# Moving the last attention's key and value preparation into earlier stages, and splitting a scatter-add chain in two

### Which function is being tuned?

```
x = x + xattn0(layernorm(x), ctx, mask)   # 16 heads of 8
x = x + ffn0(layernorm(x))                # 8 experts, top 2, at most 320 tokens each
x = x + xattn1(ctx, layernorm(x))         # exponential features, 16 heads
x = x + ffn1(layernorm(x))                # 16 experts, each takes its best 128 tokens, plus a shared one
x = x + xattn2(layernorm(x), ctx)         # 16 heads of 8, clipped softmax
x = x + ffn2(layernorm(x))                # 16 experts, dense sum with gates, plus a shared one
x = x + xattn3(layernorm(x), ctx)         # 16 heads of 64
x = x + ffn3(layernorm(x))                # 8 experts, top 1

# xattn3, the one whose preparation is moved
Q = einsum('bsm,hmd->bhsd', xn, Wq);  K = einsum('bsm,hmd->bhsd', ctx, Wk);  V = einsum('bsm,hmd->bhsd', ctx, Wv)
A = softmax(Q @ K^T / sqrt(64));  x += concat_heads(A @ V) @ Wo
```

### What was edited?

The values of the last attention are made in eight rounds on TensorE, ScalarE and GpSimd, inside the ten rounds of the first search. The keys are made before the third attention: the projections are copied by VectorE, and each of eight products runs as two matmuls of 64 rows, on different row groups, into separate banks, with no mask. Buffers of the earlier attentions move to the weight ring, since A and Vb now hold these results for longer. Scatter-adds of even experts go to the old DRAM array and those of odd experts to a second one that starts as zeros; each waits for the last but one. The third block reads both arrays and adds them. The statistics are taken tile by tile, each operation waiting for the last, as soon as a tile of x is complete. The router's matmuls of a half wait only for that half.

```diff
+        kb2 = wring[:, 3, 0:1024].rearrange("p (b r s k) -> p b r s k", b=B, r=2, s=2)
+        xb2 = wring[:, 2, 1024:1536].rearrange("p (j k d) -> p j k d", j=2, k=2)
+        xbT2 = wring[:, 3, 1024:1536].rearrange("p (j q) -> p j q", j=2)
+        qT2 = PT[:, 0, 0, :].rearrange("p (j q) -> p j q", j=2)
+        rd2 = PT[:, 0, 1, :].rearrange("p (j q) -> p j q", j=2)
+        ob2 = PT[:, 1, 0, :].rearrange("p (j q) -> p j q", j=2)
+        kT3 = kblk[:, 1, :].rearrange("p (i n) -> p i n", i=4)
+        A3 = A[:, :, :, :].rearrange("p b (q c s) k -> p q s c b k", q=4, c=2)
...
             sp.wait_ge(S("x_shared"), 2)
             sp.dma_start(xd_t, x[:, :, :]).then_inc(S("x_stored"), 16)
+            load_weights(1, 3, 3)
             for u in range(4, 16):
                 sp.wait_ge(S("x_down"), 32 + u - 3)
                 load_weights(1, u, u % 4)
             sp.wait_ge(S("x_down"), 32 + 16)
             for u in range(2):
                 load_weights(2, u, u)
-            sp.wait_ge(S("added"), 16 * 16)
-            sp.dma_start(x[:, :, :], xd_t).then_inc(S("x_in"), 16)
+            for p in range(2):
+                sp.wait_ge(S(f"sent{p}"), 160 + 8 * 16)
+            xd_odd_t = xd_odd.rearrange("(t p) d -> p t d", p=P)
+            for h, landed in enumerate(("x_in", "x_back")):
+                half = slice(4 * h, 4 * h + 4)
+                sp.dma_start(x[:, half, :], xd_t[:, half, :]).then_inc(S(landed), 16)
+                sp.dma_start(ysum[:, 0, half, :], xd_odd_t[:, half, :]).then_inc(S(landed), 16)
+            sp.wait_ge(S("attn_done"), 3)
+            for e in range(5, 8):
+                sp.dma_start(w3[:, e * F3_UNIT:(e + 1) * F3_UNIT], fw3[e]).then_inc(S("w3_in"), 16)
             for u in range(2, 8):
                 sp.wait_ge(S("down2"), done_value(2, u - 2))
                 load_weights(2, u, u % 2)
...
-                            pool.wait_ge(S("kmm"), EARLIER["kmm"][layer] + c - 1)
-                        pool.tensor_tensor(
-                            out=kblk[:, c % 2, 0:512].rearrange("p (b h k) -> p b h k", b=B, h=2),
-                            in0=projT[:, c % 2, :].rearrange("p (b k) -> p b k", b=B).unsqueeze(2).broadcast_to([P, B, 2, KEYS]),
-                            in1=m[:, :].unsqueeze(1).unsqueeze(3).broadcast_to([P, B, 2, KEYS]),
-                            op=ALU.mult).then_inc(S("kblk"), 1)
-                        pool.wait_ge(S("kblk"), 14 + c + 1)
+                            pool.wait_ge(S("kblk"), 12 + B * c + b + 1)
+
+            def mask_values3():
+                pool.wait_ge(S("pair_of"), 1)
+                for c in range(8):
+                    pool.wait_ge(S("projT"), c + 1)
+                    if c >= 2:
+                        pool.wait_ge(S("kmm"), 8 + c - 1)
+                    pool.tensor_tensor(
+                        out=kblk[:, c % 2, 0:512].rearrange("p (b h k) -> p b h k", b=B, h=2),
+                        in0=projT[:, c % 2, :].rearrange("p (b k) -> p b k", b=B).unsqueeze(2).broadcast_to([P, B, 2, KEYS]),
+                        in1=hm64[:, :].unsqueeze(1).unsqueeze(3).broadcast_to([P, B, 2, KEYS]),
+                        op=ALU.mult).then_inc(S("kblk"), 1)
 
             def rsqrt(n):
...
-                    pool.indirect_dma_start(xd, bass.IndirectOffsetOnAxis(idx[:, e:e + 1], 0), eo[:, e % 3, :], None,
-                                            compute_op=ALU.add).then_inc(S("added"), 16)
+                    if e >= 2:
+                        pool.wait_ge(S(f"sent{e % 2}"), 160 + 16 * (e // 2))
+                    pool.indirect_dma_start(xd_odd if e % 2 else xd, bass.IndirectOffsetOnAxis(idx[:, e:e + 1], 0), eo[:, e % 3, :], None,
+                                            compute_op=ALU.add).then_inc(S(f"sent{e % 2}"), 16)
 
...
-                        if c + 1 < 16:
-                            proj(c + 1)
-                        pe.wait_ge(S("kblk"), 14 + c + 1)
-                        if c >= 2:
-                            pe.wait_ge(S("a_sb"), 6 + c - 1)
-                        if c < 8:
-                            mm = pe.matmul(bank[2 + c % 2][:, :], aw3_sb[:, 0, c, :], kblk[:, c % 2, 0:512], start=True, stop=True)
-                        else:
-                            for b in range(B):
-                                mm = pe.matmul(bank[2 + c % 2][:, b * D:(b + 1) * D], kblk[:, c % 2, b * P:(b + 1) * P],
-                                               aw3_sb[:, 3, c - 8, :], start=True, stop=True)
-                        mm.then_inc(S("kmm"), 1)
+
+            def values3():
+
+                def proj(c):
+                    if c >= 2:
+                        pe.wait_ge(S("projT"), c - 1)
+                    pe.matmul(bank[c % 2][:, 0:BK], aw3_sb[:, 2, c, :], ctx_sb[:, :], start=True, stop=True).then_inc(S("proj"), 1)
+
+                def out(c):
+                    pe.wait_ge(S("kblk"), 4 + c + 1)
+                    if c >= 2:
+                        pe.wait_ge(S("a_sb"), 6 + c - 1)
+                    for b in range(B):
+                        mm = pe.matmul(bank[2 + c % 2][:, b * D:(b + 1) * D], kblk[:, c % 2, b * P:(b + 1) * P],
+                                       aw3_sb[:, 3, c, :], start=True, stop=True)
+                    mm.then_inc(S("kmm"), 1)
+                return proj, out
+
+            def values3_first():
+                proj, out = values3()
+                pe.wait_ge(S("aw3_in"), 16)
+                proj(0)
+                proj(1)
+                out(0)
+                proj(2)
+
+            def values3_beside(i):
+                proj, out = values3()
+                for c in ((), (), (3, 4), (), (), (5, 6), (), (), (7,), ())[i]:
+                    proj(c)
+                if i not in (2, 5, 8):
+                    out((1, 2, None, 3, 4, None, 5, 6, None, 7)[i])
+
+            def keys3():
+
+                def proj(c):
+                    if c >= 2:
+                        pe.wait_ge(S("projT"), 11 + c - 1)
+                    pe.matmul(bank[3 + c % 2][:, 0:BK], aw3_sb[:, 1, c, :], ctx_sb[:, :], start=True, stop=True).then_inc(S("proj"), 1)
+
+                def out(c):
+                    q = c // 2
+                    if c == 2:
+                        pe.wait_ge(S("projT"), 10 + 1)
+                    if c % 2 == 0 and q >= 2:
+                        pe.wait_ge(S("a_sb"), 14 + 2 * (q - 1))
+                    pe.wait_ge(S("projT"), 11 + c + 1)
+                    for s in range(2):
+                        rows3 = slice(64 * s, 64 * s + 64)
+                        mm = pe.matmul(bank[((5, 6), (7, 0))[q % 2][s]][:, (c % 2) * BK:(c % 2 + 1) * BK], aw3_sb[rows3, 0, c, :],
+                                       kT3[rows3, c % 4, :], start=True, stop=True)
+                        if c % 2:
+                            mm.then_inc(S("kmm"), 1)
+
...
                 pe.wait_ge(S("wqT"), 1)
+                keys3()
...
-                pe.wait_ge(S("f_xTc"), 2 * (layer + 1))
                 pe.wait_ge(S("wr_in"), 64)
                 for t in range(T):
+                    if t % 4 == 0:
+                        pe.wait_ge(S("f_xTc"), 2 * layer + t // 4 + 1)
...
                     mm.then_inc(S("counted"), 1)
+                    if layer == 0:
+                        values3_beside(i)
...
-                        if c + 1 < 16:
-                            proj_out(c + 1)
-                        act.wait_ge(S("kmm"), 8 + c + 1)
-                        if c < 8:
-                            dst = A[:, :, 2 * c:2 * c + 2, :]
-                            src = bank[2 + c % 2][:, :].rearrange("p (b h k) -> p b h k", b=B, h=2)
-                        else:
-                            dst = VP3[:, :, c - 8, :]
-                            src = bank[2 + c % 2][:, :].rearrange("p (b n) -> p b n", b=B)
-                        copy(dst, src).then_inc(S("a_sb"), 1)
+
+            def values3():
+
+                def proj_out(c):
+                    act.wait_ge(S("proj"), 1 + c + 1)
+                    if c >= 2:
+                        act.wait_ge(S("kblk"), 4 + c - 1)
+                    copy(projT[:, c % 2, :], bank[c % 2][:, 0:BK]).then_inc(S("projT"), 1)
+
+                proj_out(0)
+                for c in range(8):
+                    if c + 1 < 8:
+                        proj_out(c + 1)
+                    act.wait_ge(S("kmm"), 8 + c + 1)
+                    copy(VP3[:, :, c, :], bank[2 + c % 2][:, :].rearrange("p (b n) -> p b n", b=B)).then_inc(S("a_sb"), 1)
+
+            def keys3():
+                for q in range(4):
+                    act.wait_ge(S("kmm"), 16 + 2 * q + 2)
+                    for s in range(2):
+                        copy(A3[:, q, s], bank[((5, 6), (7, 0))[q % 2][s]][:, :].rearrange("p (c b k) -> p c b k", c=2, b=B)
+                             ).then_inc(S("a_sb"), 1)
 
             def attention(layer):
...
-            def stats(n):
-
-                for t in range(T):
```

(122 more changed lines are left out.)

28 lines of the change are left out of this document (3 added, 25 removed).

### What does the profiler show before the change?

One profiled execution on the slowest core, in us unless ns is written; L12 is line 12 of the kernel. 1 busy time (PEld: TensorE's weight loads), 2 busy tenths in 40 slices (PEclk: granted clock), 3 DMA queues, 4 the chain that ended last, 5 costly groups with the idle time before them and its releaser, 6 DMA issues.

```text
span 704.4 us, 7100 instructions
## 1 busy us (share of the span) xinstructions
PE 469.8 (67%) x2438; PEld 295.9 (42%) x2440; DVE 300.2 (43%) x758; ACT 174.4 (25%) x358; POOL 171.7 (24%) x190
## 2 busy tenths in 40 slices
PE   5995322995388847638777538479997879532983
PEld 2674212673144424424454314243333647431662
DVE  4894763132545455851212125553442078530220
ACT  2551001442022201002322214121213543201331
POOL 5000003767400000012554320000004624222232
PEclk9996555899599957757999858769999999955997
DMA  7800100455000001013765200000104020004000
GB/s 253 288 1 0 33 0 20 116 161 174 27 1 1 1 7 27 1 34 84 212 186 163 45 24 1 0 1 11 34 24 159 9 87 1 1 15 159 18 14 1
DMA packets 29476, 42.17 MB, mean 60 GB/s; under 512 B 7076, under 2 KB 23597, under 8 KB 29314
## 3 DMA queue, kind: packets, MB, share of 16 engines
q1 hardware_dynamic: 24194, 35.06, 15.2%
q0 software_dynamic: 4960, 6.27, 4.4%
q10 hardware_dynamic: 288, 0.39, 0.2%
HBM read 33.31 MB, written 9.12 MB: 60 GB/s over the span
## 4 chain that ended last, share of the span: by engine, by line
PE 40%; DVE 22%; issue 14%; DMA 10%; POOL 7%; ACT 5%; POOLq 0%; SPq 0%; DVEq 0%; ACTq 0%
DMA residual<-eo,idx 5%; PE bank L981 3%; PE bank L746 3%; PE bank L989 3%; DMA xgr<-rows,idx 2%; PE bank L1026 2%; DVE ind L1952 2%; PE bank L1030 2%; PE bank L886 2%; PE bank L1022 2%; DVE PT L1732 2%; POOL rstd L451 2%; PE bank L902 2%; PE bank L1074 1%; DVE lg L1657 1%
## 5 line engine op out<-in xcount | busy, mean ns | idle before, releaser
L451 POOL TENSOR_TENSOR rstd<-ve,neghalf 128x8 f32<-128x8 f32 x8 | 13.2, 1651 | 184.1 <-DVE ve L1561 184.1
L442 POOL TENSOR_TENSOR kblk<-projT,hm 128x512 f32<-128x512 f32 x16 | 16.6, 1039 | 85.3 <-ACT projT L1239 85.3
L515 POOL DMA_INDIRECT residual<-eo,idx x16 | 25.3, 1581 | 41.7 <-DVE eo L2045 22.8
L2038 DVE SCALAR_TENSOR_TENSOR PT<-bank,xgr,sg 128x512 f32<-128x512 f32 x16 | 12.0, 750 | 53.8 <-ACT sg L1464 53.8
L1239 ACT ACTIVATE PT<-bank 128x512 f32<-128x512 f32 x48 | 26.9, 594 | 30.8 <-PE bank L1182 22.8
L655 PE MATMUL bank<-A,xaT 128*128 128x512 f32 x64 | 30.7, 602 | 2.4 <-ACT xaT L1239 2.4
L486 POOL DMA_INDIRECT A<-rows,from_row x20 | 19.2, 958 | 53.1 <-DVE from_row L1886 47.3
L902 PE MATMUL bank<-ind,ones_bf 128*128 128x56 bf16 (+1 forms) x160 | 12.1, 231 | 29.3 <-DVE ind L1952 29.3
L508 POOL DMA_INDIRECT xgr<-rows,idx x16 | 15.7, 983 | 58.2 <-DVE idx L1900 53.6
L2067 DVE TENSOR_TENSOR PT<-bank,sg 128x352 f32<-128x352 f32 x15 | 7.9, 525 | 51.4 <-ACT sg L1498 51.4
L981 PE MATMUL bank<-pr,wbig 128*128 128x320 f32 x64 | 24.6, 472 | 0.7 <-ACT pr L1239 0.7
(11 more groups left out here) (373 smaller groups left out, 1138.5 us busy)
## 6 DMA issues: line engine op xcount, KB each, us to landing
wbig<-in_fw SPq DMA_DIRECT2D x16, 768.0 KB, 4.5
wbig<-in_fw SPq DMA_DIRECT2D x8, 544.0 KB, 5.3
wbig<-in_fw SPq DMA_DIRECT2D x8, 512.0 KB, 7.1
wbig<-in_aw SPq DMA_DIRECT2D x1, 2048.0 KB, 9.1
sorted_rows<-rowpad SPq DMA_DIRECT2D x1, 1950.0 KB, 18.1
Vb<-sorted_rows SPq DMA_DIRECT2D x3, 650.0 KB, 5.5
wbig<-in_fw SPq DMA_DIRECT2D x8, 192.0 KB, 2.3
choices<-rowpad SPq DMA_DIRECT2D x1, 1024.0 KB, 20.8
```

Source lines behind the costliest of these rows:

```text
L451: pool.tensor_tensor(out=rstd[:, :], in0=ve[:, :], in1=neghalf[:, :], op=ALU.pow).then_inc(S("ln_rstd"), 1)
L515: pool.indirect_dma_start(xd, bass.IndirectOffsetOnAxis(idx[:, e:e + 1], 0), eo[:, e % 3, :], None, compute_op=ALU.add).then_inc(S("added" ...
```

### How fast was the old version?

| what | us |
|---|---|
| median of 3 executions (lowest, highest) | 708.72 (705.32, 714.51) |
| the profiled execution, its time | 706.18 |
| its span | 704.4 |
| TensorE busy | 469.8 (67%) |
| VectorE busy | 300.2 (43%) |
| ScalarE busy | 174.4 (25%) |
| GpSimd busy | 171.7 (24%) |

### What happened to the run time?

Change in run time: -3.7%.

The changed kernel took 682.14 us (median of 10, 676.09 to 685.70) beside 709.55 us for the kernel before (median of 10, 703.85 to 720.79). The ratio is 0.9632, with a 95% interval of 0.9587 to 0.9677. The profiled execution took 685.17 us, its span is 683.4 us, and the mean granted clock was 0.806. The profile before came from one of the faster executions and this one from one of the slower, so the two spans differ by 21.0 us where the medians differ by 27.4. Single stages must therefore be read one by one. Where some executions of a kernel ran in a slower state, its ratio is that of the fast ones alone, while its median is of all of them.

What follows compares the result with a forecast made beforehand. Three stretches carry the sum: serial preparation, scatter-add steps (landing-bound, then set by TensorE with its neighbours), and the reload; with search and statistics, 708.7 - 24 - 12 + 2 + 2 - 1 = 676. Predicted 675 us, between 664 and 687.

Steps and rivals of the forecast that it cites:

- the preparation: Before the last attention: values and keys made earlier let the normalisation scale start at 536.5, removing about 24 us.
- the step of the scatter-adds: Second FFN, 15 steps of 4.70 us: two chains take the landing off the path, 3.9 us each, 12 us less.
- the reload: Reading x back after the second FFN, 7.17 us with statistics: more bytes, additions and key rounds, plus 2 in all.
- the search: First search's rounds: a value product beside VectorE's comparison overhangs a little at clock 0.5, plus 2 us.
- the keys "mostly" hidden: At the reload: the key rounds (eight copies, projections, row-tiled products) should mostly hide beside it; plus 2 us in all.
- Twice the bytes, two additions and chained statistics: At the reload: reading two arrays, adding them and taking statistics in a chain add about 1.5 us.
- The statistics inside the attentions: In the attentions: together with the split router wait they give back 1 to 2 us, entered as 1.

### Why was the prediction right, and where its sum was off?

The kernel got faster by 27.4 us in one comparison (682.14 us beside 709.55) and by 25.1 us in a second (685.27 beside 710.41). The forecast was 675 us, between 664 and 687. Both large gains that it named, the preparation and the step of the scatter-adds, came at about their size, and the result lies some 7 us above the forecast. Its terms made 33.7 us less where 27.4 were measured. Of the 6.3 us between, the reload is 4.6, the preparation 1.3 and the search 0.6, and the scatter-adds gave 0.9 more than forecast.

**The main cause is that the serial preparation of the last attention went into stages in which engines waited.** In the profile before, eight value and eight key rounds ran alone between the third FFN and the last attention. That FFN with the preparation took 103.7 us, and takes 81.0 after the change, 22.7 us less, where 24 were forecast. With only the eight value rounds put back the kernel took 691.77 us, with 91.8 us in that stage and 3.3 us less in the first FFN and its search. So the values gain 10.9 us there and pay 3.3 us for their early place. The other 11.9 us are what is left for the keys, the statistics after that FFN among them; no run put the keys back, so their share is this remainder and not a measurement.

**The second cause is the second chain of scatter-adds.** The forecast held that the landing of each addition set the 4.70 us step of the second FFN, and took 3.9 us for two chains. The step became 3.84 us, 12.9 us less over 15 steps, and GpSimd's 18.8 us of waiting for landings went away. Its additions then waited 27.2 us for the experts' rows (8.8 of them before the first addition), and TensorE was busy 51.2 of 59 us at the full clock, so the experts' own work sets the step now, as was forecast. With one chain put back the step was 4.61 us and 21.0 us of those waits returned. Yet the kernel took 692.01 us then, ratio 0.9755 beside 0.9632, so the second chain is worth some 8 to 9 us net. The rest is given back at the reload, as the next point tells.

**The step that failed is the reload, forecast at 2 us more, the keys "mostly" hidden.** From the last scatter-add to the next normalisation scale it took 9.7 us before and 16.3 after, 6.6 more.
- Twice the bytes, two additions and chained statistics were forecast at 1.5 us and cost 3.9: with the key rounds left out the stretch was 13.6 us against 9.7 before. On VectorE the additions and the chained statistics took 6.1 us there, where the grouped statistics took 2.6 before the change; that is 3.5 of the 3.9.
- The key rounds were left 0.5 us and cost 2.7, which is 16.3 less 13.6. They stand in front of the additions in VectorE's order. They ran from 391.3 to 400.3 us, while the last scatter-add had begun at 390.04. In the run without keys x was in 7.4 us after that start, which gives about 397.5 us here (an estimate). VectorE began to add at 400.3, right behind the last key copy.
- With a single chain of additions the last one lands later against the key rounds, x came in after they had ended, and the stretch was 13.2 us. The faster the additions, the less there is to hide the keys behind.

**The search was forecast right in size, 2 us against a measured 2.6, and that is in part luck.** The reason given was that a value product, at the low clock, overhangs VectorE's comparison. It did so in three of the ten rounds, where VectorE waited 0.86 to 0.87 us for its counts instead of 0.65. In six rounds it waited 0.47 to 0.48 us: the added work had raised the clock (0.69 over router and search, 0.50 before, and 0.50 again with the values put back), and the counts took 0.39 us beside 0.57. Over the ten rounds the waits came to 6.3 us against 6.5, so neither cost nor gain. What cost the time was not forecast: VectorE was held by GpSimd for 3.4 us, as the last section shows. The values' early place cost 3.3 us by the run that put them back.

**The statistics inside the attentions were forecast as 1 us of gain with the router's waits.** With them at the ends, the kernel took 689.42 us beside 685.27 on the same chip (ratios 0.970 and 0.964, the intervals overlapping). They are probably worth a little more than was forecast, some 4 us.

**The longer second and third attention were not in the forecast, and their cause stays open.** The profile had them 3.3 and 4.8 us longer, TensorE doing the same matmuls at a lower clock, and it was tempting to blame the statistics inside them. For the third that is not shown: two profiles of one kernel with the statistics at the ends had it at 46.1 and 52.2 us. The profile before had 47.3 us, near the lower of these, so a difference of this size between two single profiles is no evidence there. The second took 77.4 or 77.5 us in all four profiles with the statistics inside and the values early, and 73.8 to 75.9 in the four others (before the change, with the statistics at the ends twice, with the values late). That repeats too well for chance, but either part undone made it shorter, so no one part is shown to be the cause.

Added up, the preparation, the scatter-adds, the reload and the first FFN with its search give -22.7 - 12.9 + 6.6 + 2.6 = -26.4 us, close to the 27.4 between the medians. The two profiled spans differ by only 21.0, as the other stages add some 6 us in them. Whether these cancel in the medians is not shown.

### What carries over to other kernels?

Work put "beside" a wait is free only if every engine that takes part in it has nothing due there, and if it does not hold up another engine's work: look where it stands in the in-order program of the engine that ends the stage (here VectorE's key copies ahead of the statistics), and at what runs on the other engines at that moment (here GpSimd's masking beside VectorE's comparisons). When a chain of waits is split in two, price what was hiding behind the old chain as well. And when TensorE's clock changes between executions, take a second profile of the same kernel before a stage difference of a few per cent is explained.

### What did the runs show of the hardware?

VectorE operations with two inputs in SBUF were held while GpSimd ran its masking. In the profile before (start us, us, engine, line, operation, tiles, count), such an operation took 0.22 us:

```profile
76.98 0.22 DVE L1807 TENSOR_TENSOR rk<-rp,rm 128x64 f32<-128x64 f32 x1
```

In the changed kernel, with a masking on GpSimd over the same time:

```profile
75.66 2.04 POOL L457 TENSOR_TENSOR kblk<-projT,hm 128x512 f32<-128x512 f32 x2 [7.66 <-ACT projT L1299]
75.87 0.91 DVE L1882 TENSOR_TENSOR rk<-rp,rm 128x64 f32<-128x64 f32 x1
...
76.81 0.96 DVE L1883 TENSOR_TENSOR rk<-rk,rev 128x64 f32<-128x64 f32 x1
...
88.30 2.11 POOL L457 TENSOR_TENSOR kblk<-projT,hm 128x512 f32<-128x512 f32 x2 [7.05 <-ACT projT L1299]
...
88.99 0.22 DVE L2035 SCALAR_TENSOR_TENSOR best<-bank,cand 128x56 f32<-128x56 f32 x1 [0.47 <-PE bank L957]
...
89.49 0.99 DVE L2026 TENSOR_TENSOR cand<-best,kstep 128x56 int32<-128x56 int32 x1
```

Each of the long ones ended as a masking of about 1.04 us ended. The operation at 88.99, which has one of its inputs in PSUM (bank), took its usual 0.22 us during a masking. Five such holds on the chain (0.91, 0.96, 0.69, 0.99 and 0.99 us in place of 0.22 to 0.23) add 3.4 us to the search and its router. The same five stand in all six profiles with the values early, within 0.03 us. With the values put back behind the third FFN there is no masking here and each took 0.22 us again:

```profile
76.09 0.22 DVE L1878 TENSOR_TENSOR rk<-rp,rm 128x64 f32<-128x64 f32 x1
```

The Trainium skill, page "SBUF — State Buffer", section "Who interferes with whom", says that an operation of VectorE with two SBUF inputs contends with one of GpSimd that reads SBUF, and that the one that issues second fully blocks. The trace agrees: the holds have the length of what was left of the masking.

TensorE's clock differed between executions of one kernel by enough to move a stage by 6 us (0.72 and 0.60 over the same 224 matmuls). The Trainium skill, page "TensorE: Matmul & The Clock Gate", section "What's actually happening", says that the throttled state is the default and activity releases it, and that the same kernel can measure differently from run to run. The search agrees with the first (0.50 with little work, 0.69 with the values added) and the two profiles with the second.
